# Context load split in two over two queues, and the low products of two slabs moved behind the high ones

## The chip, the cores and the metric

One Trainium2 chip, all 8 NeuronCores. Each core runs the same program on its own 128 token rows, without talking to the others, so the kernel takes as long as its slowest core. The metric is the device time of that core in microseconds (us); lower is better. In each core TensorE (PE) multiplies, VectorE (DVE), ScalarE (ACT) and GpSimd (POOL) do the elementwise work, and SyncE (SP) only issues transfers (DMAs). ScalarE issues DMAs too, on a queue of its own. Both queues feed the same 16 DMA engines.

## The reference

Two transformer layers over `x` of shape (4, 256, 256), each an attention over a context and a mixture of experts with 2 of 8 chosen and one shared expert. What matters here is the first layer:

```
x = x + attention0(layernorm(x), ctx)
    # query = ctx @ Wq.T + bq; key = ctx @ Wk.T + bk
    # att = softmax(query @ key.T); x_m = xn @ att.T
x = x + ffn0(layernorm(x))
    # gu = xn @ gate_up.T ; act = silu(gate) * up * combine ; y = act @ down.T
    # 8 experts of 176 and a shared one of 352: 1760 hidden columns
x = x + attention1(layernorm(x), ctx, pos)    # 32 heads, rotary angles from pos; k, v = ctx @ Wkv
x = x + ffn1(layernorm(x))
```

All inputs and outputs are float32.

## The kernel before

Everything is issued in an order written out by hand, one list for each engine, with semaphores between the engines. A core owns 128 rows, the partitions of its tiles.

**Loads.** SyncE issues nearly all loads on one queue, in this order: `ctx_s` (the transposed context and the first layer's query and key weights and biases, 128 rows by 514 columns, 257 KB), the main part of `tok_s` (`x`, an identity matrix, gate weights), the key and value weights `wkv` of the second attention, five slabs of `hid0_s` (the gate and up weights of the first mixture, 768 KB each but for the last), the down weights, and the second layer's weights. ScalarE issues a single load before its own work: the `ANGLES` columns of `tok_s` (36 KB: positions, frequencies, phases).

**Head.** TensorE first runs six idle products on a constant tile `stir` (L454, `stirred(5, 6)`), then waits for `ctx_loaded` and makes `Q0` (L487) and `K0` (L488). VectorE fills part of `kz` with zeros, waits for the angles, turns them into reduced angles in six short linked steps (L1094 to L1099), and only then copies `Q0` to `qT0` (L1101). ScalarE copies `K0` to `kT0` (L837). The energies (L493) need both copies. Softmax, the products with the values, and the normalisation of `xa` into `xn_b` follow.

**Slabs.** The 1760 hidden columns are worked through in five slabs of 384 (the last 224). Weights and rows are each split into a float16 high part and a float16 rest, and a product is the sum of three: high rows by high weights, low rows by high weights, high rows by low weights. In the rows below these read `xnT_h_b` with `hid_h`, `xnT_l_b` with `hid_h`, and `xnT_h_b` with `hid_l`. The high weights come from ScalarE (L826 for slab 0 in four pieces, L818 for the others in two halves). The low weights are the difference of loaded and high weights, made by GpSimd (L393 in slab 0, L398 in the others) except for the second halves of slabs 3 and 4, which VectorE makes (L1049) once it is done with slab 1.

`hidden0(s)` (L511) issues the twelve products of slab s: six for the gate, six for the up half, each of two 128-row chunks by the three kinds. In slab 0 the low weights come second; in the other slabs they come third. Gate and up results of slab s lie in two PSUM banks, which alternate between even and odd slabs. ScalarE takes a tanh of the gate result (`half0`, L874), VectorE makes `both` (L1055) and then the weighted product `act0` (L1155), TensorE transposes it (`turn0`, L542), ScalarE copies it (`take0`, L881), and TensorE multiplies it with the down weights (`down0`, L555) into one accumulator `Y0`.

**Order on TensorE.** The block after `turn("b")` reads: slab 0, slab 1, `context_values(0)`, `context_values(1)` (L482, the second attention's values from the context), then

```python
            turn0(0)
            hidden0(2)
            turn0(1)
            down0(0)
            hidden0(3)
            turn0(2)
            down0(1)
```

and on in the same way to `down0(4)`, after which come the key transposes of the second attention (L568). On ScalarE the copies of the context values (`take_context_values`, L864) stand between `half0(1)` and the high part of the second half of slab 3 (L818), and VectorE's L1049 waits for that high part.

Of the kernel before, what the change touches and what calls it, by code (L numbers as in the profile page):

```python
# [18 lines left out]
P = 128  # L19
# [60 lines left out]
def xattn_moe_kernel(nc, ctx_in, tok_in, att_in, hid0_in, down0_in, w1_in, w2_in, b2_in, bout_in, out):  # L80
    with ExitStack() as ctx:
# [240 lines left out]

        @block.sync
        def _(sp):
            sp.dma_start(ctx_s[:], ctx_in).then_inc(ctx_loaded, 16)
            sp.dma_start(tok_s[:, ANGLES.stop:], tok_in[:, ANGLES.stop:]).then_inc(tok_loaded, 16)

            def slab(i):
                lo, n = SLABS[i]
                part = slice(2 * DC * lo, 2 * DC * (lo + n))  # L330
                sp.dma_start(hid0_s[:, part], hid0_in[:, part]).then_inc(slab_loaded[i], 16)

            sp.dma_start(att_s[:, ATT["wkv"]], att_in[:, ATT["wkv"]]).then_inc(wkv_loaded, 16)
            for i in range(len(SLABS)):
                slab(i)
            full, cut = N0 // P, 2 * SLAB // P
            sp.dma_start(down0_s[:, 0:cut], down0_in[:, 0:cut]).then_inc(down0_loaded[0], 16)
            sp.dma_start(down0_s[:, cut:full], down0_in[:, cut:full]).then_inc(down0_loaded[1], 16)
            sp.dma_start(down0_s[0:hid0(full), full], down0_in[0:hid0(full), full]).then_inc(down0_loaded[1], 16)
            sp.dma_start(att_s[:, ATT["wkv"].stop:], att_in[:, ATT["wkv"].stop:]).then_inc(att_loaded, 16)  # L340
            sp.dma_start(bout_s[:], bout_in.partition_broadcast(P)).then_inc(bout_loaded, 16)
            sp.dma_start(w1_s[:], w1_in.rearrange("(k p) n -> p k n", p=P)).then_inc(w1_loaded, 16)
            sp.dma_start(w2_s[:], w2_in).then_inc(w2_loaded, 16)
            sp.dma_start(b2_s[:], b2_in).then_inc(b2_loaded, 16)

            sp.wait_ge(slots_set, 1)
            sp.wait_ge(kz_set, 2)
            for part, (groups, _) in enumerate(KEYS):
                sp.wait_ge(kaT_ready, part + 1)
                gs = slice(groups[0], groups[-1] + 1)  # L350
                for j in range(HG):
                    r = slice(SLOT * j, SLOT * (j + 1))
                    landed = kz_first if part == 0 and j < HG // 2 else kz_ready[part]
                    sp.dma_start(kz[r, j, gs], kaT[r, gs]).then_inc(landed, 16)
            sp.wait_ge(y_ready, 1)
            sp.dma_start(out, y[:]).then_inc(out_stored, 16)
            sp.wait_ge(out_stored, 16)
# [90 lines left out]
        def _(pe):  # L448
# [34 lines left out]

            pe.wait_ge(stir_set, 1)
            stirred(5, 6)
            pe.wait_ge(ctx_loaded, 16)
            mm(Q0, wqT, ctxT, start=True, stop=True).then_inc(qk0_psum, 1)  # L487
            mm(K0, wkT, ctxT, start=True, stop=True).then_inc(qk0_psum, 1)  # L488
            stirred(5, 1)
# [21 lines left out]
            def hidden0(s):  # L511
                if s >= 2:
                    pe.wait_ge(act0_ready, s - 1)

                kinds = [(xnT_h, hid0_h, hid0_high[s], xnT_high["b"]), (xnT_l, hid0_h, None, xnT_low["b"])]
                kinds.insert(1 if s == 0 else 2, (xnT_h, hid0_l, hid0_low[s], None))
                for w, place in enumerate((gate0_place(s), up0_place(s))):
                    for kind, (rows, weights, weights_ready, rows_ready) in enumerate(kinds):
                        for c in range(DC):
                            if s == 0 and weights_ready is not None:  # L520
                                pe.wait_ge(weights_ready, DC * w + c + 1)
                            elif w == 0 and weights_ready is not None:
                                pe.wait_ge(weights_ready, DC)
                            if s == 0 and w == 0 and rows_ready is not None:
                                pe.wait_ge(rows_ready, c + 1)
                            part = weights[:, piece0(s, c)].rearrange("p (w n) -> p w n", w=2)[:, w]
                            last = mm(place, rows["b"][:, c * P:(c + 1) * P], part, start=(kind == 0 and c == 0),  # L527
                                      stop=(kind == len(kinds) - 1 and c == DC - 1))
                    last.then_inc(hid0_psum, 1)
                    if s == 0 and w == 0:  # L530
                        gate0()

# [40 lines left out]
            stirred(2, 1)  # L573
            hidden0(0)
            hidden0(1)
            context_values(0)
            context_values(1)
            turn0(0)
            hidden0(2)
            turn0(1)  # L580
# [220 lines left out]
        def _(sc):  # L801
# [23 lines left out]
            def first_high(w, k):  # L825
                copy(hid0_h[:, first_piece(w, k)], hid0_s[:, first_piece(w, k)]).then_inc(hid0_high[0], 1)  # L826

            sc.dma_start(tok_s[:, ANGLES], tok_in[:, ANGLES]).then_inc(ang_loaded, 16)
            sc.wait_ge(spare_set, 1)
            act(spare[:, 2:3], spare[:, 0:1], ACT.Exp)  # L830
# [1 line left out]
            for lo in range(KZ_CUT, HG * G * S // 2, 512):  # L832
                last = nc.scalar.mul(kz_words[:, lo:lo + 512], stir[:], 0.0)
            last.then_inc(kz_set, 1)
            sc.wait_ge(ctx_loaded, 16)
            sc.wait_ge(qk0_psum, 2)
            act(kT0[:], K0, ACT.Identity, bias=bk).then_inc(k0_ready, 1)  # L837
            sc.wait_ge(tok_loaded, 16)
# [115 lines left out]
            groups, place, _ = PIECES[-1]  # L954
# [396 lines left out]
```

## Time and profile before

| | |
|---|---|
| Time, median of 3 runs | 75.65 us (75.24 to 75.97) |
| Time of the profiled execution | 75.99 us |
| Its span, slowest core (core 1) | 74.1 us |
| Spans of the other cores | 72.3 to 72.9 us |
| PE busy / weight loads | 65.2 us (88%) / 41.9 us |
| DVE, ACT, POOL busy | 49.7, 42.8, 49.3 us |
| DMA | 10.22 MB, mean 138 GB/s |

The span is from the first to the last instruction of one core; about 1.9 us of the time lie outside it. An engine's busy time is an average over stages with different limits, so it does not say what a change in one stage is worth. The granted clock is 1.000 on most cores for the whole span (0.994 and 0.997 on cores 4 and 5), while the rows show single matmuls of the same shape at two speeds, for TensorE runs at one of two levels, 1.2 or 2.4 GHz.

### The profile page before, as it was taken

Reading aid. Unit: us, or ns where it says so; the run is one execution under the profiler, and the core shown is the slowest. Engines: PE = TensorE matmul, PEld = TensorE weight load, DVE = VectorE, ACT = ScalarE, POOL = GpSimd, SP = SyncE. Lnnn points to the kernel's source line nnn. Section 1 sums busy time; section 2 is a strip of 40 time slices with the busy share of each in tenths; the row PEclk is TensorE's granted clock in tenths of the full one; section 3 lists DMA queues with packets and bytes.
Section 4 is the critical chain, followed back from the end, with each engine's and each line's share of the span. In section 5 each row is a group of like instructions: output and inputs, shape, how many; then the busy total and the mean of one; then the engine's idle time right before and its main releaser. Section 6 shows DMA issues by size and latency. Waiting matters only on the chain.

```text
span 74.1 us, 1593 instructions; the slowest of 8 cores (72.3 to 74.1 us)
## 1 busy us (share of the span) xinstructions
PE 65.2 (88%) x543; PEld 41.9 (57%) x543; DVE 49.7 (67%) x161; ACT 42.8 (58%) x108; POOL 49.3 (67%) x77
## 2 busy tenths in 40 slices
PE   2978999699699999999899789999999888999950
PEld 1242726246285857988583246676675435896730
DVE  2958288888696998220784798777925268879720
ACT  3903077599969832240884269767974481598300
POOL 7905732989999999993305899999999800045700
PEclk9999999999999999999999999999999999999999
DMA  0799999999999669996122240000000000000002
GB/s 1 201 166 303 299 275 299 318 309 330 343 329 262 232 170 331 326 350 239 48 53 56 72 106 9 0 0 0 9 0 0 0 0 0 9 0 0 0 0 71
DMA packets 3145, 10.22 MB, mean 138 GB/s; under 512 B 601, under 2 KB 1346, under 8 KB 3010
## 3 DMA queue, kind: packets, MB, share of 16 engines
q1 hardware_dynamic: 2994, 10.09, 45.1%
q8 instruction: 4, 0.07, 0.3%
q10 hardware_dynamic: 144, 0.04, 0.3%
q14 instruction: 3, 0.02, 0.2%
HBM read 9.47 MB, written 0.13 MB: 130 GB/s over the span
## 4 chain that ended last, share of the span: by engine, by line
PE 71%; ACT 7%; DVE 6%; DMA 5%; POOL 4%; issue 2%; DVEq 0%; ACTq 0%
PE bank L527 9%; PE bank L555 8%; PE bank L676 6%; PE bank L660 6%; DMA ctx_s<-in_ctx 5%; POOL hid_l L398 4%; PE bank L634 4%; PE bank L454 4%; PE bank L276 3%; PE bank L493 3%; PE bank L278 3%; PE bank L277 3%; PE bank L542 2%; PE bank L602 2%; PE bank L688 2%
## 5 line engine op out<-in xcount | busy, mean ns | idle before, releaser
L454 PE MATMUL bank<-stir 128*128 128x512 f16 x30 | 10.2, 455 | 1.3 <-POOL stir L370 1.3
L940 ACT ACTIVATE hid_h<-bank 128x512 f32<-128x512 f32 x16 | 9.6, 604 | 2.4 <-PE bank L660 2.2
L420 POOL TENSOR_TENSOR w_l<-w_s,w_h 128x1280 f16<-128x1280 f32 x4 | 10.5, 2617 | 0.3
L398 POOL TENSOR_TENSOR hid_l<-hid_s,hid_h 128x768 f16<-128x768 f32 (+1 forms) x6 | 9.8, 1662 | 0.3 <-ACT hid_h L818 0.3
L1207 DVE TENSOR_REDUCE qa<-bank 128x4 f16<-128x1024 f32 x7 | 8.5, 1227 | 1.3 <-PE bank L634 1.3
L445 POOL TENSOR_TENSOR hid_l<-hid_l 128x128 f16<-128x128 f32 (+1 forms) x6 | 3.3, 561 | 8.0 <-ACT hid_l L980 6.8
L555 PE MATMUL bank<-down_s,act0T 128*128 128x256 f32 (+1 forms) x28 | 6.7, 380 | 0.0
L818 ACT CAST hid_h<-hid_s 128x768 f16<-128x768 f32 (+1 forms) x8 | 5.9, 789 | 0.0
L660 PE MATMUL bank<-qmT,kz 128*128 128x128 f16 x60 | 5.2, 219 | 0.4 <-ACT qmT L934 0.3
L454 PEld LDWEIGHTS bank<-stir 128*128 128x128 f16 x30 | 3.2, 111 | 4.1 <-issue 1.4
L660 PEld LDWEIGHTS bank<-qmT,kz 128*128 128x128 f16 x60 | 4.0, 97 | 2.3 <-ACT qmT L934 1.0
L555 PEld LDWEIGHTS bank<-down_s,act0T 128*128 128x128 f32 (+1 forms) x28 | 5.0, 190 | 0.5
L527 PE MATMUL bank<-hid_l,xnT_h_b 128*128 128x384 f16 (+1 forms) x20 | 4.6, 313 | 0.7 <-POOL hid_l L398 0.7
L393 POOL TENSOR_TENSOR hid_l<-hid_s,hid_h 128x384 f16<-128x384 f32 x4 | 3.6, 913 | 2.5 <-ACT hid_h L826 2.5
L676 PE MATMUL bank<-hid_h,va 128*32 128x128 f32 x128 | 5.2, 279 | 0.0
L527 PE MATMUL bank<-hid_h,xnT_h_b 128*128 128x384 f16 (+1 forms) x20 | 4.6, 312 | 0.1
L634 PE MATMUL bank<-kz,qT 128*128 128x512 f16 x16 | 4.6, 382 | 0.0
L527 PE MATMUL bank<-hid_h,xnT_l_b 128*128 128x384 f16 (+1 forms) x20 | 4.6, 313 | 0.0
L874 ACT ACTIVATE half<-bank,half_factor 128x384 f32<-128x384 f32 (+1 forms) x5 | 2.9, 573 | 2.7 <-PE bank L527 2.7
L1055 DVE SCALAR_TENSOR_TENSOR both<-half,bank 128x384 f32<-128x384 f32 (+1 forms) x5 | 2.6, 514 | 2.1 <-ACT half L874 2.1
L276 PE MATMUL bank<-xnT_h_c,w_h 128*128 128x128 f16 x20 | 3.6, 219 | 0.3 <-DVE xnT_l_c L1043 0.3
L415 POOL CAST w_h<-w_s 128x1280 f16<-128x1280 f32 x3 | 3.8, 1252 | 0.0
(236 smaller groups left out, 166.8 us busy)
## 6 DMA issues: line engine op xcount, KB each, us to landing
hid_s<-in_hid SPq DMA_DIRECT2D x4, 768.0 KB, 10.8
w_s<-in_w SPq DMA_DIRECT2D x2, 1280.0 KB, 26.1
down_s<-in_down SPq DMA_DIRECT2D x1, 896.0 KB, 17.9
down_s<-in_down SPq DMA_DIRECT2D x1, 768.0 KB, 16.3
att_s<-in_att SPq DMA_DIRECT2D x1, 517.0 KB, 19.2
hid_s<-in_hid SPq DMA_DIRECT2D x1, 448.0 KB, 14.7
ctx_s<-in_ctx SPq DMA_DIRECT2D x1, 257.0 KB, 3.8
att_s<-in_att SPq DMA_DIRECT2D x1, 256.0 KB, 6.3
```

What stands on the lines that cost most here:

```text
L276: nc.tensor.matmul(to, ah, bh, start=first, stop=False)
L398: g.tensor_tensor(hid0_l[:, part], hid0_s[:, part], hid0_h[:, part], ALU.subtract).then_inc(hid0_low[s], 1)
L420: g.tensor_tensor(rest_of, src, high, ALU.subtract).then_inc(low, 1)
L454: mm(bank[:, k, 0:512], stir[:, 0:P], stir[:], start=True, stop=True)
L527: last = mm(place, rows["b"][:, c * P:(c + 1) * P], part, start=(kind == 0 and c == 0), stop=(kind == len(kinds) - 1 and c == DC - 1))
L555: last = mm(Y0, act0T[0:m, c], down0_s[0:m, c], start=(c == 0), stop=(c == NC0 - 1))
L634: last = mm(natural_place(g)[:, 2 * k:2 * k + 2], qT1[:, g], kz[:, 2 * k:2 * k + 2, g], start=True, stop=True)
L660: last = mm(logits_place(i)[:, j, t], kz[0:deep, 2 * k + j, g, t * P:(t + 1) * P], rows, start=True, stop=True)
L676: last = mm(place[r, at:at + P], va[:, t, HG * g + j], wT[:, (2 * g + j // 2) % WRING, j % 2, t], start=(t == 0), stop=(t == KT - 1))
L818: copy(hid0_h[:, piece0(s, k)], hid0_s[:, piece0(s, k)]).then_inc(hid0_high[s], 1)
L940: act(wT[:, i % WRING].rearrange("p j t q -> p (j t q)"), logits_place(i).rearrange("p j t q -> p (j t q)"), ACT.Exp, scale=SCALE).then_in ...
L1207: v.tensor_reduce(qa[:, HG * g:HG * (g + 1), MAXROW], natural_place(g), X, ALU.max, negate=True).then_inc(nmax_ready, 1)
```

## The change

The context load becomes two loads of 64 rows each, the first on SyncE's queue, the second on ScalarE's, ahead of the angles. Whoever waited for the context now waits for both. In slabs 1 and 2 the products with the low weights are issued last: four high-weight products of the gate, four of the up half, then the two low products of the gate and the two of the up half. In slab 1 the two context value products stand between the high and the low part; they are gone from behind the slab. The signal that gate or up is complete comes after its own last product.

```diff
--- before.py
+++ after.py
@@ -322,7 +322,7 @@
 
         @block.sync
         def _(sp):
-            sp.dma_start(ctx_s[:], ctx_in).then_inc(ctx_loaded, 16)
+            sp.dma_start(ctx_s[0:P // 2], ctx_in[0:P // 2]).then_inc(ctx_loaded, 16)
             sp.dma_start(tok_s[:, ANGLES.stop:], tok_in[:, ANGLES.stop:]).then_inc(tok_loaded, 16)
 
             def slab(i):
@@ -483,7 +483,7 @@
 
             pe.wait_ge(stir_set, 1)
             stirred(5, 6)
-            pe.wait_ge(ctx_loaded, 16)
+            pe.wait_ge(ctx_loaded, 32)
             mm(Q0, wqT, ctxT, start=True, stop=True).then_inc(qk0_psum, 1)
             mm(K0, wkT, ctxT, start=True, stop=True).then_inc(qk0_psum, 1)
             stirred(5, 1)
@@ -514,8 +514,17 @@
 
                 kinds = [(xnT_h, hid0_h, hid0_high[s], xnT_high["b"]), (xnT_l, hid0_h, None, xnT_low["b"])]
                 kinds.insert(1 if s == 0 else 2, (xnT_h, hid0_l, hid0_low[s], None))
-                for w, place in enumerate((gate0_place(s), up0_place(s))):
-                    for kind, (rows, weights, weights_ready, rows_ready) in enumerate(kinds):
+                places = (gate0_place(s), up0_place(s))
+                order = [(w, kinds_of) for w in range(2) for kinds_of in (range(3),)]
+                if s in (1, 2):
+                    order = [(0, range(2)), (1, range(2)), (0, range(2, 3)), (1, range(2, 3))]
+                for n, (w, kinds_of) in enumerate(order):
+                    place = places[w]
+                    if s == 1 and n == 2:
+                        context_values(0)
+                        context_values(1)
+                    for kind in kinds_of:
+                        rows, weights, weights_ready, rows_ready = kinds[kind]
                         for c in range(DC):
                             if s == 0 and weights_ready is not None:
                                 pe.wait_ge(weights_ready, DC * w + c + 1)
@@ -526,7 +535,8 @@
                             part = weights[:, piece0(s, c)].rearrange("p (w n) -> p w n", w=2)[:, w]
                             last = mm(place, rows["b"][:, c * P:(c + 1) * P], part, start=(kind == 0 and c == 0),
                                       stop=(kind == len(kinds) - 1 and c == DC - 1))
-                    last.then_inc(hid0_psum, 1)
+                    if kinds_of[-1] == len(kinds) - 1:
+                        last.then_inc(hid0_psum, 1)
                     if s == 0 and w == 0:
                         gate0()
 
@@ -573,8 +583,6 @@
             stirred(2, 1)
             hidden0(0)
             hidden0(1)
-            context_values(0)
-            context_values(1)
             turn0(0)
             hidden0(2)
             turn0(1)
@@ -825,6 +833,7 @@
             def first_high(w, k):
                 copy(hid0_h[:, first_piece(w, k)], hid0_s[:, first_piece(w, k)]).then_inc(hid0_high[0], 1)
 
+            sc.dma_start(ctx_s[P // 2:P], ctx_in[P // 2:P]).then_inc(ctx_loaded, 16)
             sc.dma_start(tok_s[:, ANGLES], tok_in[:, ANGLES]).then_inc(ang_loaded, 16)
             sc.wait_ge(spare_set, 1)
             act(spare[:, 2:3], spare[:, 0:1], ACT.Exp)
@@ -832,7 +841,7 @@
             for lo in range(KZ_CUT, HG * G * S // 2, 512):
                 last = nc.scalar.mul(kz_words[:, lo:lo + 512], stir[:], 0.0)
             last.then_inc(kz_set, 1)
-            sc.wait_ge(ctx_loaded, 16)
+            sc.wait_ge(ctx_loaded, 32)
             sc.wait_ge(qk0_psum, 2)
             act(kT0[:], K0, ACT.Identity, bias=bk).then_inc(k0_ready, 1)
             sc.wait_ge(tok_loaded, 16)
```

ScalarE's list, its first rows before:

```order
L800 UNCONDITIONAL_BRANCH
L828 DMA tok_s<-in_tok 128x72
L830 ACT_TABLE_LOAD
L830 ACTIVATE spare<-spare 128x1
L833 ACTIVATE kz<-stir 128x512 x2
L837 ACTIVATE kT<-bank,ctx_s 128x256
```

and now:

```order
L808 UNCONDITIONAL_BRANCH
L836 DMA ctx_s<-in_ctx 64x514
L837 DMA tok_s<-in_tok 128x72
L839 ACT_TABLE_LOAD
L839 ACTIVATE spare<-spare 128x1
L842 ACTIVATE kz<-stir 128x512 x2
```

The load of the context half stands ahead of the load of the angles (`tok_s<-in_tok`, 72 columns) and of everything else that ScalarE does.

TensorE's list from slab 1 to the first product of slab 2, before (`hid_h` and `hid_l` are high and low weights, `xnT_h_b` and `xnT_l_b` high and low rows; the row with `att_s,ctx_s` is the context values, that with `tok_s,act` is `turn0(0)`):

```order
L527 MATMUL bank<-hid_h,xnT_h_b 128x384 x2
L527 MATMUL bank<-hid_h,xnT_l_b 128x384 x2
L527 MATMUL bank<-hid_l,xnT_h_b 128x384 x2
L527 MATMUL bank<-hid_h,xnT_h_b 128x384 x2
L527 MATMUL bank<-hid_h,xnT_l_b 128x384 x2
L527 MATMUL bank<-hid_l,xnT_h_b 128x384 x2
L482 MATMUL bank<-att_s,ctx_s 128x256 x2
L542 MATMUL bank<-tok_s,act 128x128 x3
```

and now:

```order
L536 MATMUL bank<-hid_h,xnT_h_b 128x384 x2
L536 MATMUL bank<-hid_h,xnT_l_b 128x384 x2
L536 MATMUL bank<-hid_h,xnT_h_b 128x384 x2
L536 MATMUL bank<-hid_h,xnT_l_b 128x384 x2
L482 MATMUL bank<-att_s,ctx_s 128x256 x2
L536 MATMUL bank<-hid_l,xnT_h_b 128x384 x4
L552 MATMUL bank<-tok_s,act 128x128 x3
```

Eight high-weight products and the context values now stand ahead of the first low-weight product, where four products stood; the transposes of `turn0(0)` follow the slab itself and no longer the context values. Slab 2 has the same new order without the context values.

## Rows read from the trace of the kernel before

**Rows 1.** The page, the chain that ended last: share of the span by engine.

```profile
PE 71%; ACT 7%; DVE 6%; DMA 5%; POOL 4%; issue 2%; DVEq 0%; ACTq 0%
```

**Rows 2.** Spans by core: us from first to last instruction, granted clock.

```profile
core 0: 72.3 us, clock 1.000
core 1: 74.1 us, clock 1.000
```

**Rows 3.** Timeline of core 1, start: start us, length us, engine, line, count [idle before].

```profile
0.74 0.40 ACTq L828 DMA_DIRECT2D tok_s<-in_tok  x1
...
1.32 2.74 PE L454 MATMUL bank<-stir 128*128 128x512 f16 x6 [1.32 <-POOL stir L370]
...
4.60 1.22 PE L487 MATMUL bank<-ctx_s 128*128 128x256 f32 x2 [0.54 <-DMA ctx_s<-in_ctx]
4.79 0.18 DVE L1094 TENSOR_TENSOR ang<-tok_s 128x24 f32<-128x24 f32 x1 [0.72 <-DMA tok_s<-in_tok]
...
5.97 0.48 DVE L1101 TENSOR_SCALAR qT<-bank,ctx_s 128x256 f32<-128x256 f32 x1
...
6.78 0.47 ACT L837 ACTIVATE kT<-bank,ctx_s 128x256 f32<-128x256 f32 x1 [3.07 <-PE bank L488]
...
7.40 2.05 PE L493 MATMUL bank<-kT,qT 128*128 128x256 f32 x4 [0.29 <-ACT kT L837]
```

**Rows 4.** The same stretch on core 0.

```profile
3.85 1.06 PE L487 MATMUL bank<-ctx_s 128*128 128x256 f32 x2
...
6.49 1.10 PE L493 MATMUL bank<-kT,qT 128*128 128x256 f32 x4 [0.29 <-ACT kT L837]
```

**Rows 5.** The same stretch on core 5.

```profile
6.14 1.13 PE L493 MATMUL bank<-kT,qT 128*128 128x256 f32 x4 [0.55 <-DVE qT L1101]
```

**Rows 6.** Chain of work on core 3, 0 to 37 us: start, length, what.

```profile
2.11 8.71 DMA hid_s<-in_hid
```

**Rows 7.** Timeline of core 1, TensorE, the slabs.

```profile
18.17 0.49 PE L527 MATMUL bank<-hid_h,xnT_h_b 128*128 128x384 f16 x2
...
19.72 0.50 PE L527 MATMUL bank<-hid_l,xnT_h_b 128*128 128x384 f16 x2 [0.73 <-POOL hid_l L398]
...
21.03 1.03 PE L482 MATMUL bank<-att_s,ctx_s 128*128 128x256 f32 x4
21.89 0.49 PE L542 MATMUL bank<-tok_s,act 128*128 128x128 f32 x3
...
25.86 0.49 PE L527 MATMUL bank<-hid_h,xnT_h_b 128*128 128x384 f16 x2
...
28.09 0.55 PE L542 MATMUL bank<-tok_s,act 128*128 128x128 f32 x3
...
34.92 1.06 PE L568 MATMUL bank<-ident,ka 128*128 128x128 f16 x16
```

**Rows 8.** The same, GpSimd.

```profile
16.42 9.77 POOL L398 TENSOR_TENSOR hid_l<-hid_s,hid_h 128x768 f16<-128x768 f32 x6 [0.27 <-ACT hid_h L818]
...
32.92 0.67 POOL L297 TENSOR_TENSOR ka<-turned,ka 128x256 f16<-128x256 f32 x1
```

**Rows 9.** The same, ScalarE.

```profile
20.80 0.62 ACT L874 ACTIVATE half<-bank,half_factor 128x384 f32<-128x384 f32 x1
22.15 0.65 ACT L864 COPY va<-bank 128x256 f32<-128x256 f32 x2 [0.73 <-PE bank L482]
```

**Rows 10.** The same, VectorE.

```profile
20.76 0.86 DVE L1155 SCALAR_TENSOR_TENSOR act<-both,comb,bank 128x176 f32<-128x176 f32 x3
...
22.12 0.86 DVE L1155 SCALAR_TENSOR_TENSOR act<-both,comb,bank 128x144 f32<-128x144 f32 x3
23.56 3.11 DVE L1049 TENSOR_TENSOR hid_l<-hid_s,hid_h 128x768 f16<-128x768 f32 x2 [0.57 <-ACT hid_h L818]
```

**Rows 11.** Timeline of core 3, VectorE, the slabs.

```profile
20.48 0.86 DVE L1155 SCALAR_TENSOR_TENSOR act<-both,comb,bank 128x144 f32<-128x144 f32 x3
22.07 3.12 DVE L1049 TENSOR_TENSOR hid_l<-hid_s,hid_h 128x768 f16<-128x768 f32 x2 [0.72 <-ACT hid_h L818]
```

## The prediction

> **What bounds the kernel now.** I read the chain of work that ended last first. TensorE holds 71% of it, DMA 5% and GpSimd 4% [rows 1]: an edit counts where it takes a wait out of TensorE's list, or moves work that TensorE waits for. Then the spans by core: the slowest core has 74.1 us, the fastest 72.3 [rows 2]. The kernel's time is the slowest core's, so the second question is what makes core 1 late.
>
> The timeline of the start answers it. On core 1 TensorE ends its six idle products at 4.06 (1.32 + 2.74), stands still for 0.54 us and starts `Q0` at 4.60, released by the context's DMA; the four energy products start at 7.40 and take 2.05 us [rows 3]. On core 0 `Q0` starts at 3.85 with no wait for a DMA, and the energies start at 6.49 and take 1.10 [rows 4]. The same four products at about half the pace are TensorE at 1.2 instead of 2.4 GHz; it had idled before them. Late context and late clock together are (7.40 + 2.05) - (6.49 + 1.10) = 1.86 us, all of core 1's lateness of 1.8. Most cores are not late in this way. On core 3 the chain begins with the first slab, whose load takes until 10.82 [rows 6]: an earlier context alone would do little there.
>
> The slabs come next. On core 1 slab 1 starts at 18.17. After four products TensorE needs the low weights, which GpSimd has ready only just before 19.72, and it idles 0.73 us [rows 7]. GpSimd itself runs without a gap through its six pieces [rows 8]; it can't be hurried. A second wait stands at 28.09, `turn0(2)`: slab 3 starts at 25.86, and its twelve products at 0.164 each (19.72 to 21.03 is eight of them) end at 27.83. That is 0.26 us of waiting for VectorE's `act0`, which is late because VectorE makes low weights from 23.56 on, 0.57 us after it was free, having waited for ScalarE's high part [rows 7, 10]. ScalarE is late there in its turn, since it waited 0.73 us for the context values [rows 9].
>
> **The slab edit, on core 1.** TensorE's work is the same; only its order changes. Slab 1 starts at 18.17 and has eight high-weight products, 1.31 us, to 19.48, and the context values, 0.86 (21.03 to 21.89 [rows 7]), to 20.34. The low weights are ready by 19.7, so that wait goes. Four low products take 0.66: the end is 21.00, against 21.89 before, 0.89 earlier. What is late next is `act0` of slab 0, on VectorE: 20.76 + 0.86 = 21.62 [rows 10], which nothing in this edit moves. `turn0(0)` starts near 21.68 instead of 21.89, so 0.21 is left of the 0.89.
>
> Slab 2 starts 0.21 earlier, near 22.01, and its first low product comes after eight others, near 23.32. GpSimd's pieces take (19.72 - 16.42) / 2 = 1.65 each [rows 7, 8], so its fourth is ready near 23.0: no wait. Before, the low product would have been wanted near 22.9, for a wait of at most 0.1. TensorE therefore gains 0.21 to 0.27 up to the end of slab 3: 27.83 becomes 27.6.
>
> On ScalarE the gate of slab 1 is complete later than before, near 20.85 (20.34 and two low products, and their way out), against a tanh start of 20.80 [rows 9]: 0.1 at most. The context values, however, are ready at 20.4, so their copies start when the tanh ends, near 21.45, instead of 22.15; the high part behind them gains 0.7 too. VectorE is free from `act0` of slab 1 at 22.12 + 0.86 = 22.98 [rows 10] and can start its low weights there instead of at 23.56. It gains 0.57, and with it everything that it does until `act0` of slab 2. `turn0(2)` is then released near 28.09 - 0.57 = 27.52, while TensorE gets there at 27.56 to 27.6. I take 27.56: **the gain is 0.53 us**. From there TensorE's list is the same and without another wait for the slabs. The key transposes at 34.92 [rows 7] need GpSimd's last `ka`, ready at 32.92 + 0.67 = 33.59 [rows 8]; that cover of 1.3 us shrinks to 0.8 and holds.
>
> On the cores that the first slab's load bounds it is a little more. On core 3 VectorE is free at 21.34 and starts its low weights at 22.07 [rows 11]: 0.73 to win. I take 0.7 there. So all cores gain 0.5 to 0.7, and the order of the cores stays.
>
> **The head edit.** Its own instructions: one more issue on ScalarE's queue, 0.40 us like the one at 0.74 [rows 3]. ScalarE's first act that anyone waits for is the copy of `K0`, before which it idles 3.07 us [rows 3]: that issue costs nothing. The angles are another matter, for they are issued 0.4 later and behind 128 KB. On core 1 VectorE began with them at 4.79 and `qT0` was complete at 6.45; `kT0` was complete at 7.25 [rows 3]. So angles may come 0.8 us later before they decide. On core 5 there is no such room: there the energies waited for `qT0` [rows 5], but that core, like all others, ends over 1 us before core 1.
>
> What the split does to the landing no row shows. Bound it from the rows: the best is TensorE finding the context there when its idle products end, which saves the 0.54 of core 1 [rows 3] and may save the low clock too, together up to 1.86; the worst is no earlier landing. An own loss by slower halves is also possible, since each half is a DMA with its own start and end. The bytes are the same and go through the same engines; what gets shorter is the list of rows for each queue, and the angles' small rows no longer run among the context's. I take 0.1 us, near the lower end, as the volume is unchanged and both issues start at 0.74. The Trainium skill (DMA: Bandwidth & Descriptors, Issuing engines are not separate DMA queues) says that DMAs of all issuing engines run on the same 16 DMA engines and that several issuers save only issuing time; by it the split gives nothing. No row of before has the context on two queues, so the trace neither supports nor contradicts that yet.
>
> **Sum.** Against the profiled execution, 75.99 (span 74.1 and 1.9 around it): 75.99 - 0.53 - 0.10 = 75.36. It lay 0.34 above the median of 75.65; taken from the median, 75.02, and I say **75.0 us**. A difference below 1%, 0.75 us, is about what a measurement of this kernel can't tell from none, and the forecast lies just inside it.
>
> **Rivals.**
> - *The head edit frees the late core.* The context lands before TensorE has finished its idle products, TensorE never stops, and its clock is up by the energies. Then core 1 is like core 0, and the time is set by cores of up to 72.9 less 0.6: 72.3 + 1.9 = 74.2 us. For it: core 1's lateness is wholly of this kind [rows 3, 4]. Against it: the same bytes over the same engines.
> - *The split does nothing.* The two halves land together when the one did. What is left is the slab edit, 75.65 - 0.53 = 75.1 us. The skill's section named above would have it so.
> - *The slab edit is eaten.* The low products of slab 2 wait for GpSimd after all, or gate and tanh of slabs 1 and 2, which are complete later, hold VectorE. Then only the head's 0.1 is left: 75.55 us. Against it: 0.3 us of room at GpSimd's fourth piece. On core 3 the same sum comes out with almost none.
> - *Slower: the angles come too late.* They now queue behind half the context, and `qT0` stands behind them on VectorE, the energies behind `qT0`. It decides once they land over 0.8 us later on the late core. At 1.2 later the energies start 0.4 later and TensorE has idled longer ahead of them; if its clock then stays low for one more group of four such products, that is 2.05 - 1.10 = 0.95 more [rows 3, 4]: 75.65 - 0.53 + 0.4 + 0.95 = 76.5 us. For it: core 5 waits for `qT0` already [rows 5]. Against it: 0.4 is the only delay that is certain.
>
> **Chances.** Forecast 0.42, late core freed 0.22, split does nothing 0.16, slab edit eaten 0.10, angles late 0.10. The range is 74.0 to 76.1: the runs of before alone spread by 0.3 to either side, so I put 0.2 below the freed core and 0.5 above 75.55; it leaves out the angles' case and a part of the freed core's, 0.15 together. Faster by over 1% (below 74.9) is the freed core and 0.18 of the forecast's own spread (74.7 to 75.3): 0.40. Slower by over 1% is 0.10. The rest, 0.50, is within 1%.
>
> **What the profile after would show.** TensorE's low products of slab 1 without a wait, right behind the context values. `turn0(0)` waiting for VectorE instead, near 0.6 us. ScalarE's copies of the context values without a wait, and VectorE's low weights of slab 3 starting as `act0` of slab 1 ends. No wait, or under 0.1, at `turn0(2)`. From slab 0's first product to the key transposes each core is 0.5 to 0.7 us shorter. At the head, `Q0` waits for a DMA on fewer cores, and the angles' first step starts up to 0.5 later. The prediction is wrong if the slowest core is again over 1 us behind the others for a late clock, in more runs or fewer than before: that alone moves the time by more than the edit's sum.

## The result

| | before | after |
|---|---|---|
| Time, median | 75.67 us (75.24 to 75.97, 4 runs) | 77.98 us (77.66 to 78.35, 4 runs) |
| Time of the profiled execution | 75.99 us | 77.66 us |
| Its slowest span | 74.1 us, core 1 | 75.7 us, core 0 |

The changed kernel is slower: ratio 1.0315 with a 95% interval of 1.023 to 1.040, 2.3 us. The forecast was 75.0 us in a range of 74.0 to 76.1. Ratios and intervals here compare only executions in the chip's faster state, while the medians take in all of them, so a median can stand higher than its ratio says.

The spans by core come first, answering to [rows 2]: core, span, mean granted clock.

```profile
core 0: 75.7 us, clock 0.999
core 1: 74.8 us, clock 0.977
...
core 5: 72.8 us, clock 1.000
```

Before, one core was late and seven lay at 72.3 to 72.9. Now one core (5) lies there and seven take 74.4 to 75.7. This is a loss on nearly every core, not a worse outlier. The chain by engine [rows 1] on the page after:

```profile
PE 57%; DVE 18%; ACT 10%; DMA 7%; issue 3%; ACTq 1%; DVEq 0%
```

TensorE's share fell from 71% to 57%, and the DMA's rose. The chain of core 0 in order of time (start, length, what) names the DMA:

```profile
1.34 5.28 DMA tok_s<-in_tok
8.36 2.07 PE bank L493 x4
```

It is the load of the angles, issued at 1.34. The timeline of core 0, start, answers to [rows 3, 4]:

```profile
0.74 0.57 SPq L325 DMA_DIRECT2D ctx_s<-in_ctx  x1
0.75 0.56 ACTq L836 DMA_DIRECT2D ctx_s<-in_ctx  x1
...
1.34 0.86 ACTq L837 DMA_DIRECT2D tok_s<-in_tok  x1
...
4.04 1.22 PE L487 MATMUL bank<-ctx_s 128*128 128x256 f32 x2
...
6.22 0.47 ACT L846 ACTIVATE kT<-bank,ctx_s 128x256 f32<-128x256 f32 x1 [1.45 <-PE bank L488]
...
6.65 0.18 DVE L1103 TENSOR_TENSOR ang<-tok_s 128x24 f32<-128x24 f32 x1 [2.58 <-DMA tok_s<-in_tok]
...
7.82 0.48 DVE L1110 TENSOR_SCALAR qT<-bank,ctx_s 128x256 f32<-128x256 f32 x1
...
8.36 2.07 PE L493 MATMUL bank<-kT,qT 128*128 128x256 f32 x4 [1.81 <-DVE qT L1110]
```

Read it in pairs with [rows 4]. The context products start at 4.04 against 3.85, so the context hardly moved. The angles' first step starts at 6.65; on this core it had started at 3.99, and on the eight cores at 3.98 to 4.79, now at 5.15 to 7.02. `kT` is ready at 6.69, but VectorE copies `Q0` to `qT` only behind the angles, at 7.82. TensorE stands still for 1.81 us and then runs the energies at half speed, 2.07 against 1.10 us: they end at 10.43 instead of 7.59, 2.84 us later.

The same on core 0 before, with GpSimd's start on slab 1:

```profile
3.99 0.12 DVE L1094 TENSOR_TENSOR ang<-tok_s 128x24 f32<-128x24 f32 x1
...
5.10 0.48 DVE L1101 TENSOR_SCALAR qT<-bank,ctx_s 128x256 f32<-128x256 f32 x1
...
5.87 0.47 ACT L837 ACTIVATE kT<-bank,ctx_s 128x256 f32<-128x256 f32 x1 [2.16 <-PE bank L488]
...
14.65 9.78 POOL L398 TENSOR_TENSOR hid_l<-hid_s,hid_h 128x768 f16<-128x768 f32 x6
```

On the late core 1 the energies now start at 8.28 instead of 7.40 [rows 3] and take 1.71 instead of 2.05 us: only 0.54 later at their end. The loss fell on the cores that had been good. The half speed did not come on all of them: the energies take 2.07 or 2.08 us on cores 0, 3, 4 and 6, 1.71 and 1.74 on cores 1 and 2, and 1.13 on cores 5 and 7.

The slabs, core 0 again, answering to [rows 7 to 10]:

```profile
18.07 9.78 POOL L398 TENSOR_TENSOR hid_l<-hid_s,hid_h 128x768 f16<-128x768 f32 x6 [0.27 <-ACT hid_h L826]
...
21.12 1.03 PE L482 MATMUL bank<-att_s,ctx_s 128*128 128x256 f32 x4
...
21.98 0.81 PE L536 MATMUL bank<-hid_l,xnT_h_b 128*128 128x384 f16 x4
...
22.99 0.64 ACT L873 COPY va<-bank 128x256 f32<-128x256 f32 x2
23.33 0.55 PE L552 MATMUL bank<-tok_s,act 128*128 128x128 f32 x3 [0.53 <-DVE act L1164]
...
24.55 3.78 DVE L1058 TENSOR_TENSOR hid_l<-hid_s,hid_h 128x768 f16<-128x768 f32 x2
...
29.75 0.55 PE L552 MATMUL bank<-tok_s,act 128*128 128x128 f32 x3 [0.35 <-DVE act L1164]
```

Everything that the slab edit promised on TensorE and ScalarE is there. The low products follow the context values without a wait, where core 1 had waited 0.73 [rows 7]; `turn0(0)` waits 0.53 for VectorE, for which 0.6 was forecast; ScalarE's copies no longer wait; VectorE starts its low weights without the 0.57 [rows 10]. Yet the two pieces take 3.78 us instead of 3.11. Counted from GpSimd's start on slab 1, VectorE ends them at 24.55 + 3.78 - 18.07 = 10.26 us, and before at 23.56 + 3.11 - 16.42 = 10.25 [rows 8, 10]. `turn0(2)` comes 11.68 after that start, and before 11.67 [rows 7, 8]; on all eight cores it is 11.66 to 11.68 in both kernels. The stage gained nothing at all. On core 0 the whole loss stands ahead of it: GpSimd starts slab 1 3.42 us later (18.07 against 14.65), and from there to the end of the span it is 57.6 us in both kernels.

### The profile page after: what moved, and what is told of

It is laid out like the page before. It is cut to its first block, busy times and chain, and to the rows that moved or that the text cites. A ratio compares the mean times of both kernels' runs of the same rounds, so it can differ in the third digit from the quotient of the medians.

```text
span 75.7 us, 1594 instructions; the slowest of 8 cores (72.8 to 75.7 us)
## 1 busy us (share of the span) xinstructions
PE 66.1 (87%) x543; PEld 42.8 (57%) x543; DVE 50.3 (66%) x161; ACT 42.9 (57%) x108; POOL 49.5 (65%) x77
## 4 chain that ended last, share of the span: by engine, by line
PE 57%; DVE 18%; ACT 10%; DMA 7%; issue 3%; ACTq 1%; DVEq 0%
DMA tok_s<-in_tok 7%; PE bank L565 6%; PE bank L684 6%; PE bank L668 6%; PE bank L642 4%; DVE hid_l L1058 4%; ACT hid_h L826 4%; PE bank L454 4%; DVE act L1164 3%; PE bank L276 3%; PE bank L493 3%; PE bank L278 3%; PE bank L277 3%; PE bank L610 2%; DVE both L1064 2%
## 5 line engine op out<-in xcount | busy, mean ns | idle before, releaser
L890 ACT ACTIVATE act0T<-bank 128x384 f32<-128x384 f32 (+1 forms) x5 | 2.3, 452 | 2.8 <-PE bank L552 2.8
```

## The experiments

The theory was that the head edit alone costs the time, through the load of the angles behind a half of the context, and that the slab edit is eaten on VectorE, which shares something with GpSimd. Rivals: that the late issue does it, that the slabs' loads crowd the angles out, or that the slab edit costs. In the diffs + is the experiment; each names the kernel it starts from. Ratios are to the kernel before, run on the same chip, with 95% intervals. That kernel had medians of 75.06 to 76.02 us on the six chips used, so experiments are compared by ratio and not by time.

### The head edit alone, and the slab edit alone

The changed kernel without one or the other part.

> The head edit alone: the context in two halves on two queues, the slabs in the order of before. Theory A (the loss is wholly the head's: the angles come 1.2 to 3 us later, and VectorE has them ahead of the query copy; the slab edit gave nothing): 77.9 us, like the changed kernel, with the angles' first step at 5.1 to 7.1 us instead of 4.0 to 4.8. Theory B (the slab edit did give its 0.5 us, and the head lost more): 78.5 us. Theory C (the slab edit is what costs): 75.7 us.

Measured: 78.52 us, ratio 1.0349 (1.0233 to 1.0466); the angles' first step at 5.84 to 7.65 us.

> The slab edit alone: the context as one load, slabs 1 and 2 with the low products last and the context values within slab 1. Prediction's sum: 0.53 us faster than before, 75.1 us, with VectorE's low weights of slab 3 over 0.57 us earlier. Theory P (VectorE's low-weight subtraction has to wait until GpSimd's running subtraction ends, since both read two SBUF tiles): it starts earlier but takes 2.4 us instead of 1.7 and ends when it did, the transposes of slab 2 come when they came, and the time is 75.5 to 75.7 us.

Measured: 75.84 us, ratio 1.0054 (1.0002 to 1.0105). On core 0 `turn0(2)` comes 26.21 - 14.54 = 11.67 us after GpSimd's start on slab 1, as in the kernel before. So the head edit holds the whole loss, and the slab edit is worth nothing, at best.

### Is it the late issue, or the slabs' loads?

The kernel before, with the angles issued behind ScalarE's wait for `spare`, at 1.33 us:

```
+            sc.wait_ge(spare_set, 1)
             sc.dma_start(tok_s[:, ANGLES], tok_in[:, ANGLES]).then_inc(ang_loaded, 16)
-            sc.wait_ge(spare_set, 1)
```

> The kernel before, with one thing changed: ScalarE issues the angles only once GpSimd has set a small tile, near 1.35 us instead of 0.74. The context stays one load. Theory A1 (being issued 0.6 us later is enough to fall behind the large loads of the other queue): the angles' first step at 5.1 to 7.1 us and 77 to 78 us. Theory A2 (the split itself is needed: two context halves keep the DMA engines from the angles): angles 0.6 us later, by 5.4 us at most, and 75.6 to 76.2 us.

Measured: 75.57 us, ratio 1.002 (0.997 to 1.0069). The timeline of core 1, start:

```profile
1.33 0.37 ACTq L829 DMA_DIRECT2D tok_s<-in_tok  x1
...
4.74 0.18 DVE L1094 TENSOR_TENSOR ang<-tok_s 128x24 f32<-128x24 f32 x1 [0.67 <-DMA tok_s<-in_tok]
```

Issued as late as in the changed kernel, the angles come nearly 2 us earlier than there: 4.33 to 4.93 us on the eight cores. The late issue by itself does not cost the time.

A second try, the issue written behind the first activation as well:

> The kernel before, the context one load, but ScalarE issues the angles only behind its table load and first act, near 2.4 us (0.74 before, 1.33 in the run that issued them late). Theory T (it is the time: packets that are not through by 4.0 us are late by 1.5 to 3 us, split or not): angles' first step at 5.5 to 7.5 us and 76.8 to 78.5 us. Rival Q (it is the second place on ScalarE's queue, behind the context's half, that makes them late): landing moves with the issue, by 5.9 us, and 75.7 to 76.5 us.

Measured: 75.67 us, ratio 0.9985 (0.9927 to 1.0042). Its premise missed: in the profile the issue stands at 1.34 again, so it repeats the run above and does not test a later issue. The angles' first step stands at 4.38 to 5.61 us, again without a loss.

The changed kernel, with all slabs' loads held back until the angles are there:

```
+            sp.wait_ge(ang_loaded, 16)
```

> The changed kernel, with SyncE holding the loads of the slabs until the angles have landed. In the changed kernel some 50 of the angles' 144 packets drip in between 4 and 6.5 us, while the DMA engines are fully busy but move little. Theory S (the slabs' and later loads, queued behind on the other queue, keep the angles' last packets waiting): the angles' first step at 5.0 us at the latest on all cores. Rival (the DMA engines stand nearly still between 4 and 5.5 us whatever is queued): still 5.5 to 7 us. The slabs themselves start some 2 to 4 us later, so the time is 77 to 79 us in either case.

Measured: 77.9 us, ratio 1.0235 (1.0187 to 1.0282). On core 0 the first slab is issued at 7.27, and still the angles' first step stands at 7.28. The cores don't agree, however: on four the step stands at 6.23 to 7.43, on the other four at 4.36 to 5.00, and the middle of the eight is 5.6 against 6.6 in the changed kernel. So the slabs' loads are not needed for late angles, but a part in it isn't excluded. The time can't decide it, since slabs held back cost time themselves, and the main part of `tok_s` and `wkv` were loaded as before.

### Whatever stands behind the first half is late

The head edit alone, with the angles ahead of ScalarE's half of the context:

> The changed kernel, but ScalarE issues the angles before its half of the context. Theory A (late angles cost the time): angles again by 4.0 to 4.8 us, the query copy no longer the last; the context's second half is issued some 0.6 us later, so the products start up to 0.6 us later than 4.0, and the time is 75.7 to 76.5 us. Rival (whatever is issued after the first two loads lands behind the loads queued on the other queue, here the context's half): products at 5.2 us or later on most cores and 77 us or more.

Measured: 77.07 us, ratio 1.0241 (1.0174 to 1.0307). The angles are there at 3.98 on all cores, and now the context is late: its products start at 4.75 to 6.02.

The changed kernel with both row halves on SyncE's queue, and only the angles on ScalarE's:

```
+            sp.dma_start(ctx_s[P // 2:P], ctx_in[P // 2:P]).then_inc(ctx_loaded, 16)
```

> The changed kernel with both halves of the context on SyncE's queue and the angles alone on ScalarE's, as before. Theory (the loss comes from putting a second load on ScalarE's queue at the start, not from splitting): angles by 4.0 to 5.0 us, products at 3.85 to 4.8 us, 75.5 to 75.9 us. Rival (a split load is late as such): products at 4.8 us or later, 76.5 us or more.

Measured: 77.22 us, ratio 1.0177 (1.014 to 1.0214). The timeline of core 0, start:

```profile
0.74 0.57 SPq L325 DMA_DIRECT2D ctx_s<-in_ctx  x1
0.75 0.38 ACTq L837 DMA_DIRECT2D tok_s<-in_tok  x1
1.36 0.57 SPq L326 DMA_DIRECT2D ctx_s<-in_ctx  x1
...
3.99 0.12 DVE L1103 TENSOR_TENSOR ang<-tok_s 128x24 f32<-128x24 f32 x1
5.68 1.22 PE L488 MATMUL bank<-ctx_s 128*128 128x256 f32 x2 [1.62 <-DMA ctx_s<-in_ctx]
```

Two queues are not needed for the loss: halves by rows suffice, and a half issued at 1.36 lands after 5.2.

### Another cut of the same bytes

The changed kernel with halves by columns (128 rows by 257 columns each), on two queues:

```
-            sp.dma_start(ctx_s[0:P // 2], ctx_in[0:P // 2]).then_inc(ctx_loaded, 16)
+            sp.dma_start(ctx_s[:, 0:CTX_W // 2], ctx_in[:, 0:CTX_W // 2]).then_inc(ctx_loaded, 16)
...
-            sc.dma_start(ctx_s[P // 2:P], ctx_in[P // 2:P]).then_inc(ctx_loaded, 16)
+            sc.dma_start(ctx_s[:, CTX_W // 2:], ctx_in[:, CTX_W // 2:]).then_inc(ctx_loaded, 16)
```

> The changed kernel, but the context split by columns: two loads of 128 rows by 257 columns instead of 64 rows by 514, the same bytes on the same two queues, the angles behind as in the changed kernel. Theory R (a load of 64 rows is what is slow to issue and holds back what follows): issues of 0.4 us, the angles' first step by 5.2 us, 75.5 to 76.3 us. Rival (any load ahead of the angles on their queue makes them this late): 6 to 7.3 us for the angles, 77.5 to 78 us.

Measured: 75.87 us, ratio 1.0018 (0.9957 to 1.0078); the angles' first step at 4.46 to 5.69 us. The same two loads both on SyncE's queue:

> Column halves both on SyncE's queue, the angles alone on ScalarE's. With row halves in these places the context's products started at 5.2 to 5.7 us. Theory R: products at 3.85 to 4.8 us, 75.5 to 76.0 us. Rival (splitting as such): products after 5.0 us, 77 us.

Measured: 75.45 us, ratio 1.005 (1.0001 to 1.0099). The changed kernel with 64 rows in each load, but every other row:

```
+            sp.dma_start(ctx_s[0:P:2], ctx_in[0:P:2]).then_inc(ctx_loaded, 16)
+            sc.dma_start(ctx_s[1:P:2], ctx_in[1:P:2]).then_inc(ctx_loaded, 16)
```

> The changed kernel, its halves taken as the even and the odd rows, still 64 rows by 514 columns each. Theory H (rows 0 to 63 and 64 to 127 each lie in one half of the partitions, and that is what is slow): issues still 0.57 us, but the angles by 5.2 us, 75.5 to 76.3 us. Rival (64 rows are slow wherever they lie): the angles at 6 to 7.3 us, 77.5 to 78 us.

Measured: 75.81 us, ratio 1.0071 (1.0018 to 1.0124). Its timeline, core 1, start:

```profile
0.74 0.58 SPq L325 DMA_DIRECT2D ctx_s<-in_ctx  x1
0.74 0.55 ACTq L836 DMA_DIRECT2D ctx_s<-in_ctx  x1
1.32 0.58 ACTq L837 DMA_DIRECT2D tok_s<-in_tok  x1
...
3.85 1.09 PE L487 MATMUL bank<-ctx_s 128*128 128x256 f32 x2
3.98 0.12 DVE L1103 TENSOR_TENSOR ang<-tok_s 128x24 f32<-128x24 f32 x1
```

Number of loads, queues, order, bytes and rows in each load are those of the changed kernel, and the issue takes the same 0.57. Only which rows go together differs, and with it goes most of the loss: the angles' first step stands at 3.98 to 5.25 us, and of 1.0315 there is 1.0071 left, whose interval lies just above 1. The queue view shows the same: ScalarE's queue, packets, MB and share, first the changed kernel, core 1, in the microseconds 2 to 3, 3 to 4, 4 to 5, 5 to 6 and 6 to 7:

```profile
q10 hardware_dynamic: 52, 0.10, 33.4%
q10 hardware_dynamic: 69, 0.04, 21.2%
q10 hardware_dynamic: 81, 0.02, 13.4%
q10 hardware_dynamic: 19, 0.00, 4.3%
q10 hardware_dynamic: 3, 0.00, 0.3%
```

and with every other row, core 1, in 2 to 3 and 3 to 4 (nothing later):

```profile
q10 hardware_dynamic: 87, 0.13, 57.6%
q10 hardware_dynamic: 137, 0.03, 15.2%
```

Both sum to 224 packets. Here they are all through by 4; there 103 of them, the small ones of the angles, pass after 4, the last three after 6, and the angles' first step stands at 6.57.

A part of the lateness may not come from the cut. SyncE's queue on core 1 in the microsecond 4 to 5, in the kernel before and in the changed one:

```profile
q1 hardware_dynamic: 79, 0.13, 120.9%
q1 hardware_dynamic: 36, 0.06, 116.0%
```

In both the engines are fully taken up there and move little; in 7 to 8 the changed kernel moves 0.33 MB for 100.2%. What is left of the angles at 4 us falls into this stretch. In the kernel before nothing was left on core 1. With the whole context and the angles issued at 1.34, 27 packets were left on core 7 in the second try, and its first step stood at 5.61; with halves by columns 44 were left on core 5, and it stood at 5.69. By these rows halves by rows leave more of the angles for a stretch that is slow in any case. No run tests that, and none shows what makes it slow.

The kernel with every other row changed two things at once: neighbouring rows, and rows in one half of the partitions. Two more kernels hold the number and sizes of loads equal and separate them: SyncE loads rows 32 to 95 and ScalarE 0 to 31 and 96 to 127, against 0 to 63, and 64 to 95 and 96 to 127.

> The changed kernel with the context in three loads: the contiguous rows 32 to 95 on SyncE's queue, rows 0 to 31 and 96 to 127 behind each other on ScalarE's, then the angles. Theory A (what is slow is a load that stays in one half of the partitions): the first load now reaches into both halves, so it is like the load of every other row: angles' first step at 4.0 to 5.3 us or up to 0.6 later for one more issue, and the ratio is well below that of the control beside it, near 1.01. Theory B (what is slow is neighbouring rows in loads of 64 or fewer): as in the changed kernel, angles at 5.2 to 7.0 or later, ratio 1.03 or more, and no better than the control.

> The control: the same three loads in number and size, but rows 0 to 63 on SyncE's queue and rows 64 to 95 and 96 to 127 on ScalarE's, so that each queue stays in one half of the partitions. Theory A: slow, angles at 5.2 to 7.5 us and ratio 1.03 to 1.04. Theory B: the same as the kernel beside it.

Measured: 77.46 us (75.64 to 78.47, 4 runs) and 77.63 us (77.33 to 78.34, 4 runs). The control has the ratio 1.0336 (1.0208 to 1.0463); for the middle rows no ratio can be given. In the profiled runs the angles' first step stands at 4.53 to 6.06 (middle of eight cores 4.9) against 4.67 to 7.38 (middle 6.3). That favours the half of the partitions over neighbourhood, but the profiled execution of the middle rows was the fastest of its four, and the others had late cores of 75.1 to 76.6 us too. It is not settled.

### What the clock has of it

The changed kernel with six idle products behind `K0` instead of one:

```
-            stirred(5, 1)
+            stirred(5, 6)
```

> The changed kernel with six idle products instead of one between the key product and the energies, so that TensorE has work while it waits for the late query copy. In the changed kernel it idled 1.2 to 2.9 us there, and on 6 of 8 cores the energies then ran at the 1.2 GHz level (2.07 or 1.7 us instead of 1.1). Theory K (the low clock costs about 1 us of the loss beside the wait itself): energies take 1.1 us on nearly all cores and the time is 77.0 us. Rival (the clock's share is nothing at the end, since the slab's load or VectorE sets it): 77.9 us.

Measured: 77.20 us, ratio 1.0172 (1.0134 to 1.0211). Core 0, the energies:

```profile
8.26 1.13 PE L493 MATMUL bank<-kT,qT 128*128 128x256 f32 x4 [0.83 <-DVE qT L1110]
...
16.55 9.77 POOL L398 TENSOR_TENSOR hid_l<-hid_s,hid_h 128x768 f16<-128x768 f32 x6 [0.27 <-ACT hid_h L826]
```

The angles are as late as ever (5.06 to 7.31 on the eight cores) but TensorE is kept busy, and the energies take 1.03 to 1.13 on all cores. Against the 1.0315 of the changed kernel, some 1.1 us of the loss is the low clock. The rows of core 0 say a little more. For the energies alone it is 2.07 - 1.13 = 0.94, but the low clock does not end with them: the two idle products behind them take 1.06 us instead of 0.59. From the energies' start to GpSimd's start on slab 1 it is 14.65 - 6.49 = 8.16 us in the kernel before, 18.07 - 8.36 = 9.71 in the changed one and 16.55 - 8.26 = 8.29 here. By this comparison the low clock has, of core 0's 3.42 us, 9.71 - 8.29 = 1.42 and the wait 8.36 - 6.49 = 1.87.

### What ate the slab edit

The slab edit without the head edit, and GpSimd's subtraction of slab 3 in two instructions of 384 columns:

```
+                    if s == 3:
+                        middle = (part.start + part.stop) // 2
+                        first, part = slice(part.start, middle), slice(middle, part.stop)
+                        g.tensor_tensor(hid0_l[:, first], hid0_s[:, first], hid0_h[:, first], ALU.subtract)
```

> The slab edit alone, and GpSimd's subtraction for the first half of slab 3 (768 columns, 1.65 us) issued as two of 384. The same work, one more boundary between instructions. Theory P (VectorE gets in when a GpSimd instruction ends): VectorE's first subtraction ends up to 0.8 us earlier than in the slab edit alone, the transposes of slab 2 come 0.4 to 0.6 us earlier, and the time is 75.0 to 75.2 us. Rival (the two engines slow each other at all times, whatever the boundaries): no change against the slab edit alone.

Measured: 74.76 us, ratio 0.9947 (0.9898 to 0.9996). Core 0, the slabs:

```profile
14.43 6.46 POOL L402 TENSOR_TENSOR hid_l<-hid_s,hid_h 128x768 f16<-128x768 f32 x4
...
20.84 0.92 POOL L401 TENSOR_TENSOR hid_l<-hid_s,hid_h 128x384 f16<-128x384 f32 x1
20.90 2.92 DVE L1061 TENSOR_TENSOR hid_l<-hid_s,hid_h 128x768 f16<-128x768 f32 x2
21.72 3.01 POOL L402 TENSOR_TENSOR hid_l<-hid_s,hid_h 128x384 f16<-128x384 f32 x2
...
25.59 0.49 PE L556 MATMUL bank<-tok_s,act 128*128 128x128 f32 x3
```

`turn0(2)` comes 25.59 - 14.43 = 11.16 us after GpSimd's start, 0.51 earlier than 11.67, and without a wait. The halves alone, on the kernel before:

> The kernel before with only GpSimd's subtraction for the first half of slab 3 issued as two of 384. There VectorE starts its subtraction 0.7 us into GpSimd's 1.65 us. Theory P: the next boundary comes 0.1 us after VectorE is ready instead of 0.9, so VectorE's pair ends up to 0.7 us earlier; TensorE waited 0.26 us there, so the gain is 0.2 to 0.3 us: 75.4 us. Rival (no such lock): 75.65 us.

Measured: 75.28 us, ratio 0.9964 (0.9917 to 1.0011). `turn0(2)` comes 11.40 after GpSimd's start, so the halves alone give 0.27 of the 0.51, and the slab edit adds 0.24. The times are too close to tell the two kernels apart. One line of core 0 shows VectorE's first piece, with the same 768 columns:

```profile
22.30 1.00 DVE L1053 TENSOR_TENSOR hid_l<-hid_s,hid_h 128x768 f16<-128x768 f32 x1 [0.57 <-ACT hid_h L822]
```

Set beside it the groups by shape (count, busy us, mean ns). First the changed kernel, core 5, 21 to 26 us, then the kernel before, core 1, 22.5 to 27 us:

```profile
L1058 DVE TENSOR_TENSOR hid_l<-hid_s,hid_h 128x768 f16<-128x768 f32 x1 | 2.4, 2404 | 0.0
L398 POOL TENSOR_TENSOR hid_l<-hid_s,hid_h 128x448 f16<-128x448 f32 x1 | 1.8, 1761 | 0.0
```

```profile
L1049 DVE TENSOR_TENSOR hid_l<-hid_s,hid_h 128x768 f16<-128x768 f32 x1 | 1.7, 1733 | 0.6 <-ACT hid_h L818 0.6
```

And GpSimd's last two pieces, in the same order:

```profile
21.56 3.36 POOL L398 TENSOR_TENSOR hid_l<-hid_s,hid_h 128x768 f16<-128x768 f32 x2
```

```profile
22.82 3.36 POOL L398 TENSOR_TENSOR hid_l<-hid_s,hid_h 128x768 f16<-128x768 f32 x2
```

One and the same instruction takes 1.00, 1.73 or 2.40 us. It takes longer by as much as it starts earlier (1.73 + 0.67 = 2.40), and it ends 0.8 us after GpSimd's piece in all three: 21.63 + 2.40 = 24.03 against 21.56 + 1.65 = 23.21, 23.56 + 1.73 = 25.29 against 22.82 + 1.65 = 24.47, and 22.30 + 1.00 = 23.30 against 21.58 + 0.92 = 22.50. In the last two it starts 7.14 us after GpSimd's start on slab 1, and only the length of GpSimd's piece differs. So it waits until GpSimd's piece has ended and then takes its own 0.8 us. GpSimd then waits in its turn: its 448 columns take 1.76, where 768 take 1.65.

### The best of it

That kernel with one more idle product behind `K0` (`stirred(5, 2)`), and no head edit:

> The slab edit with GpSimd's subtraction in halves, and a second idle product between the key product and the energies. The head is that of the kernel before. The halves alone measured 0.995 of before. Theory (one more idle product fills TensorE's wait for the copies, and the late clock is seen less often): 74.5 us, and no core with energies of 2.05 us in the profile. Rival (what keeps the clock low on a late core is the wait for the context ahead of it, not this one): 74.8 us, and late cores as before.

Measured: 75.04 us, ratio 0.9924 (0.9872 to 0.9976). Its interval lies below 1, so it is a little faster than the kernel before, but not shown to be faster than without the idle product, 0.9947. Late cores were to go and have not all gone: the energies take 1.63 us on core 2 and 1.35 on core 4.

## Why the prediction was wrong

**What bounds the kernel.** Right in part: the slowest core is late by what happens before the energies, and the wait for the context and the clock are its parts. But the head was read for the core that was late. What an edit there does to the seven good cores was passed over with the remark that core 5, "like all others, ends over 1 us before core 1". They are the ones that lost: 2.84 us at the energies' end on core 0, 0.54 on core 1.

**The head edit: the failed step.** "0.4 is the only delay that is certain" took the issue for the whole delay. The issue came 0.60 us later (0.74 to 1.34), but the angles came 1.78 us later on core 1 (4.79 to 6.57) and 2.66 on core 0 (3.99 to 6.65). The threshold stood the test: beyond 0.8 us the delay passes through to the energies, and on core 1 that is 1.78 - 0.8 = 0.98 against a measured 0.88. On core 0 the room was (5.87 + 0.47) - (5.10 + 0.48) = 0.76, which leaves 1.90 against a measured 1.87. The price of the clock, 0.95 for one group of energies, came on core 0 (0.97), which is not the core it was meant for: on core 1 the energies ran faster than before. Nor does it stop with the energies; on core 0 it is 1.42 in all. Mis-sized was the delay, bounded by the issue instead of by what a load behind a half by rows takes. With the measured delay the same working gives 1.90 + 0.95 = 2.85 us at core 0's energies, where 2.84 was measured; the rival was described, had 0.10, and its 76.5 us assumed a delay of 1.2 us, on core 1, and took the slab edit's 0.53 off.

**The landing of the context.** The forecast took 0.1 us, "near the lower end", and hardly any gain is there. TensorE starts its products at 3.85 to 4.97 us, against 3.85 to 4.60. The rule that the prediction weighed, that several issuers save only issuing time, holds for halves by columns (1.0018). Two other rules of the Trainium skill bear on it more. One (DMA: Bandwidth & Descriptors, Rules for kernel authors) says that two transfers to disjoint halves of the partitions serialise, and advises a single one of all 128 partitions. The other (SBUF — State Buffer, Door 1: The DMA port swizzle) says that rows 0 to 63 reach only 8 of SBUF's 16 ports for DMA. Every other row reaches all 16 by it, and so do halves by columns. The traces agree in direction: 1.035 and 1.018 for halves by rows, 1.007 for every other row, 1.002 and 1.005 for halves by columns. That ports are the mechanism is not shown here: no row names a port, and the middle rows, which reach both halves too, came out undecided.

**The slab edit.** Order, waits, ScalarE and `turn0(0)` came as worked out. The step that failed is "it gains 0.57, and with it everything that it does until `act0` of slab 2". The 3.11 us of [rows 10] were taken for VectorE's own time; they held a wait for GpSimd, which no column of idle time shows, since it lies within the instruction. The gain was put at 0.53 and measured 0.00. With GpSimd's long piece halved the slab edit is worth 0.24, and 0.51 together with the halving. The rival "slab edit eaten" named gate, tanh and GpSimd's fourth piece, but not this. The Trainium skill (SBUF — State Buffer, Who interferes with whom) has it: a VectorE instruction with two inputs in SBUF contends with a GpSimd instruction that reads SBUF; who issues first holds the shared ports for the whole instruction. Here both subtract one SBUF tile from another, and the trace agrees: 1.00 against 2.40 us, always ending 0.8 us after GpSimd's piece.

**The other rivals.** The late core was not freed, and the split did something, namely harm.

## What to carry to other kernels

If a load has to be cut, cut it by columns or by every other row, not into contiguous halves of the partitions (none of the cuts tried here was faster than the one load), and keep a small load that others wait for ahead of any such half. Before taking a row's length as an engine's own time, see whether its neighbour on shared ports was busy: a wait within an instruction turns every earlier start into a longer row. And price an edit at the head on all cores, not only on the slowest.

## What was not expected of the hardware

- Issuing a load of 64 rows takes longer (0.54 to 0.62 us) than one of 128 rows (0.37 to 0.47) or 32 rows (0.38 to 0.45), and the next issue behind it on its queue, of 128 rows, takes 0.55 to 0.87. Every other row takes as long as neighbours, 0.58, so this isn't what makes the half late.
- A load issued behind a half by rows takes 5.3 us for its 36 KB on core 0, though the half ahead of it is there by 4.04. Holding all slabs' loads back shortened it on four of eight cores and not on the others. Why it isn't through with the half stays open.
- A VectorE subtraction of 768 columns takes 1.00, 1.73 or 2.40 us by what GpSimd is doing.
- Four products take 1.10 or 2.07 us, by TensorE's clock. The idle time just ahead of them does not decide it alone: with 1.81 us of it on core 0 they take 2.07, with 1.85 on core 7 of the same execution 1.13. With five more idle products, and the angles as late as ever, they took at most 1.13 on every core, for 1.1 us of 2.3.
